# Attention's value product in float32 with 64 stationary columns on alternating halves of the array, in place of two float16 passes over split probabilities

## What was changed

`vals` becomes float32 with 64 columns. A turned unit is written once, in float32: ScalarE moves the even units, VectorE the odd ones, each with its own semaphore. The value product is one float32 matmul for each key tile; its 64 result rows go to partitions 0 to 63 or 64 to 127 of the bank, alternating, and the two halves are added as before. For the first chunk the upper half starts at column 128, so only the rest is added and the first 128 columns are copied.

```diff
--- before.py
+++ after.py
@@ -8,7 +8,6 @@
 F32 = mybir.dt.float32
 F32R = mybir.dt.float32r
 BF16 = mybir.dt.bfloat16
-F16 = mybir.dt.float16
 I32 = mybir.dt.int32
 ALU = mybir.AluOpType
 ACT = mybir.ActivationFunctionType
@@ -32,8 +31,6 @@
 RMS_EPS, LN_EPS = 1e-6, 1e-5
 SCORE_SCALE = float((NOPE + ROPE) ** -0.5)
 MASKED = -1e30
-PSCALE = 1024.0
-
 
 UNITS = [(i * P + P + CH - 1) // CH for i in range(NT)]
 FIRST = [sum(UNITS[:i]) for i in range(NT)]
@@ -162,7 +159,7 @@
         k_lo = alloc(att, "k_lo", [P, S], F32R)
         nq_hi = alloc(att, "nq_hi", [P, S], F32R)
         nq_lo = alloc(att, "nq_lo", [P, S], F32R)
-        vals = alloc(att, "vals", [P, NT, 2 * KVR], F16)
+        vals = alloc(att, "vals", [P, NT, KVR], F32)
         wq_hi = alloc(att, "wq_hi", [P, NH + 1, P], F32R)
         wq_lo = alloc(att, "wq_lo", [P, NH + 1, P], F32R)
         lsum = alloc(att, "lsum", [P, NT, 4], F32)
@@ -460,10 +457,7 @@
                     did(dve.tensor_scalar(kk[:, t, 0:KVR], z[:, t, QR:QR + KVR], rz[:, 1, t:t + 1], None, ALU.mult),
                         nk_ready if t % TPC == TPC - 1 else None)
                 own()
-                did(dve.tensor_copy(vals[:, cols, 0:KVR], kk[:, cols, 0:KVR]))
-                own()
-                did(dve.tensor_tensor(vals[:, cols, KVR:2 * KVR], kk[:, cols, 0:KVR], vals[:, cols, 0:KVR],
-                                      ALU.subtract))
+                did(dve.tensor_copy(vals[:, cols, :], kk[:, cols, 0:KVR]))
 
             def low_parts(c):
                 for k, (kind, hi, lo) in enumerate((("nT", nq_hi, nq_lo), ("kT", k_hi, k_lo))):
@@ -687,7 +681,7 @@
         oraw = sb("oraw", [KVR, S])
         tmp = sb("tmp", [KVR, CH])
         prob = sb("prob", [P, SBANKS, CH])
-        pt = [[sb(f"pt{b}{part}", [P, n, CH], F16) for part in ("hi", "lo")] for b, n in ((0, 12), (1, 16))]
+        pt = [sb(f"pt{b}", [P, n, CH]) for b, n in ((0, 12), (1, 16))]
         mx = sb("mx", [P, NT, 4])
         nm = sb("nm", [P, NT])
         l = sb("l", [P, NT])
@@ -706,8 +700,8 @@
         max_ready = sem("max_ready")
         exp_done = sem("exp_done")
         turned = sem("turned")
-        hi_ready = sem("pthi_ready")
-        lo_ready = sem("ptlo_ready")
+        even_moved = sem("even_moved")
+        odd_moved = sem("odd_moved")
         tmp_ready = sem("tmp_ready")
         l_chain = sem("l_chain")
         rl_ready = sem("rl_ready")
@@ -718,19 +712,18 @@
 
             return h * per_head + k
 
-        def transposed(v, part):
+        def transposed(v):
 
             i, n = TILE_OF[v % NU], width(v) // P
             j0, r = (v % NU - FIRST[i]) * TPC, i % TPC
-            return pt[(i // TPC) % 2][part][:, j0:j0 + n, r * P:(r + 1) * P]
+            return pt[(i // TPC) % 2][:, j0:j0 + n, r * P:(r + 1) * P]
 
         def turned_bank(v):
             return wbank[BANK[("t", v)]][:, 0:width(v)].rearrange("p (j q) -> p j q", q=P)
 
 
-        parked = [pt[0][part][:, TPC:12, :].rearrange("p (k e) n -> p k (e n)", e=2).bitcast(F32)
-                  for part in range(2)]
-        first_y = [y] + [parked[0][:, k, :] for k in range(3)]
+        parked = pt[0][:, TPC:12, :]
+        first_y = [y] + [parked[:, k, :] for k in range(3)]
 
         def parts(eng, chain, c, taken, base, y=y, yc=yc, ys=ys, before=None):
 
@@ -754,6 +747,14 @@
         def outputs(c):
             return wbank[BANK[("o", c)]]
 
+        def wait_moved(eng, h, v):
+
+            eng.wait_ge((even_moved, odd_moved)[v % 2], after(h, NU // 2, v // 2 + 1))
+
+        def low_from(c):
+
+            return 0 if c else P
+
         ident_in = g["ident_in"]
         wgi, wdi, sg, sdn, s_ffn = (g[k] for k in ("wgi", "wdi", "sg", "sdn", "s_ffn"))
         block = ctx.enter_context(nc.Block())
@@ -766,7 +767,7 @@
                 if last and (kind == "q" or kind == "t" and n >= NU):
                     return
                 if kind == "t":
-                    pe.wait_ge(lo_ready, after(h, NU, n + 1))
+                    wait_moved(pe, h, n)
                 elif kind == "q":
                     pe.wait_ge(q_taken, after(h, NC, NC + n + 1))
                 else:
@@ -798,13 +799,19 @@
             def values(h, c, at_end=False):
 
                 last = FIRST[TPC * c + 3] + UNITS[TPC * c + 3] - 1
-                pe.wait_ge(lo_ready, after(h, NU, last + 1))
-                bank_free(h, ("o", c), at_end)
-                for j in range(TPC * (c + 1)):
-                    q0 = max(0, j - TPC * c) * P
-                    for part in range(2):
-                        ins = pe.matmul(outputs(c)[:, q0:CH], vals[:, j, :], pt[c % 2][part][:, j, q0:CH],
-                                        start=(j == 0 and part == 0), stop=(j == TPC * c + TPC - 1 and part == 1))
+                kind, n = BEFORE[("o", c)]
+                if kind == "t" and not (at_end and n >= NU):
+                    last = max(last, n)
+                else:
+                    bank_free(h, ("o", c), at_end)
+                wait_moved(pe, h, last - 1)
+                wait_moved(pe, h, last)
+                full = TPC * c
+                for j in range(full + TPC):
+                    q0 = max(0, j - full) * P
+                    half = j % 2 if j < full + 2 else (j + 1) % 2
+                    ins = pe.matmul(outputs(c)[half * KVR:(half + 1) * KVR, q0:CH], vals[:, j, :],
+                                    pt[c % 2][:, j, q0:CH], start=(j < 2), stop=(j >= full + 2))
                 ins.then_inc(pv_done, 1)
 
             def step(h, v, last=False):
@@ -857,16 +864,22 @@
                     dve.tensor_reduce(nm[:, i:i + 1], mx[:, i, 0:UNITS[i]], AX_X, ALU.max,
                                       negate=True).then_inc(max_ready, 1)
 
-            def low_parts(h, v):
-                dve.wait_ge(hi_ready, after(h, NU, v + 1))
-                dve.scalar_tensor_tensor(out=transposed(v, 1), in0=turned_bank(v), scalar=PSCALE,
-                                         in1=transposed(v, 0), op0=ALU.mult, op1=ALU.subtract).then_inc(lo_ready, 1)
+            def move_odd(h, v):
+                if v % 2 == 0:
+                    return
+                dve.wait_ge(turned, after(h, NU, v + 1))
+                if starts_chunk(v) or starts_chunk(v - 1):
+                    dve.wait_ge(pv_done, after(h, NC, chunk_of(v) + 1))
+                dve.tensor_copy(transposed(v), turned_bank(v)).then_inc(odd_moved, 1)
 
             def take_outputs(h, c):
                 dve.wait_ge(on_ready, after(h, NC, c + 1))
                 dve.wait_ge(tmp_ready, after(h, NC, c + 1))
-                dve.scalar_tensor_tensor(out=oraw[:, c * CH:(c + 1) * CH], in0=outputs(c)[0:KVR, :], scalar=1.0 / PSCALE,
-                                         in1=tmp[:, :], op0=ALU.mult, op1=ALU.add).then_inc(o_taken, 1)
+                q0 = low_from(c)
+                if q0:
+                    dve.tensor_copy(oraw[:, c * CH:c * CH + q0], outputs(c)[0:KVR, 0:q0])
+                dve.tensor_tensor(oraw[:, c * CH + q0:(c + 1) * CH], outputs(c)[0:KVR, q0:CH], tmp[:, q0:CH],
+                                  ALU.add).then_inc(o_taken, 1)
 
             def step(h, v, last=False):
                 if v == SUMS_EARLY:
@@ -875,11 +888,11 @@
                     dve.tensor_reduce(l[:, 0:12], lsum[:, 0:12, :], AX_X, ALU.add).then_inc(l_chain, 1)
                 maxima_last = place(v)[1] in MAXIMA_LAST.get(place(v)[0], [])
                 if maxima_last and not (last and v >= NU):
-                    low_parts(h, v)
+                    move_odd(h, v)
                 for n in ahead(LEAD_M, v, last):
                     maximum(h, n)
                 if not maxima_last and not (last and v >= NU):
-                    low_parts(h, v)
+                    move_odd(h, v)
                 if v == SUMS_LATE:
                     dve.wait_ge(exp_done, after(h, NU, NU))
                     dve.tensor_reduce(l[:, 12:NT], lsum[:, 12:NT, :], AX_X, ALU.add).then_inc(l_chain, 1)
@@ -928,18 +941,20 @@
 
                 act.wait_ge(pv_done, after(h, NC, 2 + c + 1))
                 act.wait_ge(o_taken, after(h, NC, 1 + c))
-                act.activation(tmp[:, :], outputs(c)[KVR:P, :], ACT.Copy, scale=1.0 / PSCALE).then_inc(tmp_ready, 1)
-
-            def high_parts(h, v):
+                q0 = low_from(c)
+                act.activation(tmp[:, q0:CH], outputs(c)[KVR:P, q0:CH], ACT.Copy).then_inc(tmp_ready, 1)
+
+            def move_even(h, v):
+                if v % 2:
+                    return
                 act.wait_ge(turned, after(h, NU, v + 1))
-                if starts_chunk(v):
-
+                if starts_chunk(v) or starts_chunk(v - 1):
                     act.wait_ge(pv_done, after(h, NC, chunk_of(v) + 1))
-                act.activation(transposed(v, 0), turned_bank(v), ACT.Copy, scale=PSCALE).then_inc(hi_ready, 1)
+                act.activation(transposed(v), turned_bank(v), ACT.Copy).then_inc(even_moved, 1)
 
             def step(h, v, last=False):
```

(4 more changed lines are left out.)

## The program it belongs to

```python
# adaLN block: x is (1, 2048, 256); 16 heads, NOPE 128, ROPE 64, VD 128, latent widths QR 128 and KVR 64
h = _layernorm(x) * (1 + ca) + sa
norm_q = rmsnorm(h @ W_cq, q_scale)
norm_kv = rmsnorm(h @ W_ckv, kv_scale)                    # (2048, 64), the same for all heads
q_nope, q_rope = norm_q @ W_dq_nope, norm_q @ W_dq_rope   # per head
k_nope, value = norm_kv @ W_dk_nope, norm_kv @ W_dv
scores = jnp.einsum('bhqd,bhkd->bhqk', query, key) * scale
scores = jnp.where(causal, scores, -1000000000.0)
attn = jax.nn.softmax(scores, axis=-1)
out = jnp.einsum('bhqk,bhkd->bhqd', attn, value)
x = x + ga * (out @ W_o)
h = _layernorm(x) * (1 + cb) + sb
x = x + gb * ffn(h)        # gated, 704 hidden, weights dequantized from integers
```

## The kernel as it stood

| | before |
|---|---|
| time, median of 3 runs (lowest to highest) | 1274.09 us (1271.69 to 1274.36) |
| profiled execution: its own time, span | 1269.91 us, 1268.1 us |
| busy TensorE matmul, share of span | 1183.7 us, 93% |
| busy TensorE weight load | 876.5 us, 69% |
| busy VectorE | 938.7 us, 74% |
| busy ScalarE | 858.2 us, 68% |
| busy GpSimd | 588.6 us, 46% |
| of ScalarE: `pt0hi` writes (L938), x256 | 129.2 us |
| of VectorE: `pt0lo` writes (L862), x256 | 143.7 us |
| 600 to 800 us: TensorE, VectorE, ScalarE busy | 195.85, 156.97, 155.74 us |
| granted TensorE clock, 150 to 1000 us | 1.00 |

### One profiled run, no edit

The page is one execution under the profiler, slowest core; times in us unless marked ns, Lnnn a source line. Parts: engine busy times, 40 slices in busy tenths (PEclk is TensorE's granted clock), DMA queues, the critical chain, the costliest instruction groups (busy, mean ns, idle before and its releaser), DMA issues. The chain is left out here.

```text
span 1268.1 us, 23091 instructions
## 1 busy us (share of the span) xinstructions
PE 1183.7 (93%) x6874; PEld 876.5 (69%) x6874; DVE 938.7 (74%) x1979; ACT 858.2 (68%) x2208; POOL 588.6 (46%) x511
## 2 busy tenths in 40 slices
PE   5849999999999999999999999999999998499997
PEld 5737676767676767676767676767676766387786
DVE  4888786868686868686868686868777777566664
ACT  2638686868686868686868686868777777254221
POOL 2537464646565656555646474646565540100000
PEclk8879999999999999999999999999999999799999
DMA  9220010100000000000010101010101010560000
GB/s 261 67 70 1 2 33 12 21 17 17 17 17 17 17 17 17 17 17 17 17 25 8 33 0 33 0 33 0 33 0 33 0 34 1 147 218 1 18 17 33
DMA packets 23163, 42.37 MB, mean 33 GB/s; under 512 B 5921, under 2 KB 15777, under 8 KB 20705
## 3 DMA queue, kind: packets, MB, share of 16 engines
q1 hardware_dynamic: 22496, 39.16, 11.5%
q0 software_dynamic: 640, 2.88, 0.8%
HBM read 31.42 MB, written 10.62 MB: 33 GB/s over the span
## 5 line engine op out<-in xcount | busy, mean ns | idle before, releaser
L924 ACT ACTIVATE prob<-scores,nm 128x512 f32<-128x512 f32 (+3 forms) x640 | 397.3, 630 | 37.4 <-DVE nm L857 27.6
L854 DVE TENSOR_REDUCE mx<-scores 128x1 f32<-128x512 f32 (+2 forms) x576 | 346.4, 615 | 52.5 <-PE scores L796 51.3
L818 PE MATMUL work<-ident,prob 128*128 128x128 f32 x2176 | 331.1, 275 | 19.0 <-DVE oraw L868 12.0
L818 PEld LDWEIGHTS work<-ident,prob 128*128 128x128 f32 x2176 | 250.5, 141 | 90.0 <-issue 31.8
L792 PE MATMUL scores<-k_hi,q_hi 128*128 128x512 f32 (+3 forms) x640 | 274.5, 429 | 6.2 <-DVE q_lo L752 6.2
L938 ACT ACTIVATE pt1hi<-work 128x512 f16<-128x512 f32 (+3 forms) x384 | 208.1, 548 | 99.9 <-PE work L818 98.5
L796 PE MATMUL scores<-k_hi,q_lo 128*128 128x512 f32 (+3 forms) x640 | 253.7, 396 | 0.0
L862 DVE SCALAR_TENSOR_TENSOR pt1lo<-work,pt1hi 128x512 f16<-128x512 f32 (+3 forms) x384 | 231.4, 617 | 14.9 <-ACT pt1hi L938 14.6
L793 PE MATMUL scores<-k_lo,q_hi 128*128 128x512 f32 (+3 forms) x640 | 234.1, 366 | 0.0
L740 POOL TENSOR_TENSOR yc<-y,cosr 64x512 f32<-64x512 f32 x60 | 76.9, 1282 | 335.7 <-ACT y L947 335.7
L862 DVE SCALAR_TENSOR_TENSOR pt0lo<-work,pt0hi 128x512 f16<-128x512 f32 (+3 forms) x256 | 143.7, 582 | 80.7 <-ACT pt0hi L938 80.7
(11 more groups left out here) (210 smaller groups left out, 1659.6 us busy)
## 6 DMA issues: line engine op xcount, KB each, us to landing
cosr<-rl_scratch SPq DMA_DIRECT2D x16, 512.0 KB, 4.7
ot_scratch<-sinr SPq DMA_DIRECT2D x16, 512.0 KB, 4.2
ot<-ot_scratch SPq DMA_DIRECT2D x16, 512.0 KB, 8.8
xs<-in_L_attn_x_dram SPq DMA_DIRECT2D x4, 512.0 KB, 14.7
xn<-in_L_attn_W_o_dram SPq DMA_DIRECT2D x1, 2048.0 KB, 8.3
x<-in_L_attn_x_dram SPq DMA_DIRECT2D x1, 2048.0 KB, 12.7
out_dram<-res SPq DMA_DIRECT2D x4, 512.0 KB, 2.9
z<-in_L_attn_W_dq_nope_dram POOLq DMA_DIRECT2D x1, 1024.0 KB, 7.2
```

What stands on the lines that cost most here:

```text
L818: ins = pe.transpose(wbank[BANK[("t", v)]][:, k * P:(k + 1) * P], prob[:, v % SBANKS, k * P:(k + 1) * P], ident[:, :])
L854: dve.tensor_reduce(mx[:, i, k:k + 1], b, AX_X, ALU.max).then_inc(unit_max, 1)
L924: act.activation(prob[:, v % SBANKS, 0:n], sbank[v % SBANKS][:, 0:n], ACT.Exp, bias=nm[:, i:i + 1], accum_out=lsum[:, i, k:k + 1]).then_in ...
```

## Measured

Faster: a run takes 1.2% less time than it did.

| | before | after |
|---|---|---|
| time, median (lowest to highest) | 1272.89 us (1270.84 to 1274.36) | 1256.79 us (1256.34 to 1257.11) |
| span of the profiled execution | 1268.1 us | 1254.6 us |
| busy TensorE matmul | 1183.7 us | 1180.7 us |
| busy VectorE | 938.7 us | 775.0 us |
| busy ScalarE | 858.2 us | 730.0 us |

The changed kernel is faster by 1.2%: ratio 0.9877, 95% interval 0.9861 to 0.9894, or 16 us. The forecast was 1244 us.

What follows compares the result with a forecast made beforehand. The prediction took TensorE, busy 195.85 of 200 us in the attention loop, to set the pace. With the value product's cost net near zero and 30 us of waits recovered, 1274 - 30 = 1244 us, range 1215 to 1285.

Steps and rivals of the forecast that it cites:

- TensorE paces the loop, and the movers' load sets its short waits: Attention loop: TensorE busy 195.85 of 200 us, waiting in short stalls for VectorE and ScalarE (the movers), each near 156.
- 30 us of waits recovered: TensorE's waits before the transposes: 30 us taken as recovered by halving the writes of ScalarE and VectorE.
- a bound of 43 us of idle time before the transposes: Matmuls idle 16.0 us and weight loads 18.0 us for exponentials in 800 us, taken as 43 us over sixteen heads.
- A bank free after one write instead of two in series: Banks of turned units: each comes free after one write, which shortens TensorE's waits; part of the 30 us.
- The product's cost nets out near zero: Value product: 16 us saved over 16 heads against 6 to 19 us given back at 64 products.
- 16 us were to be saved: Value product's streaming: 0.42 us a key tile in place of 0.45, 1 us a head, 16 us over 16 heads.
- Entering and leaving half-array work: Borders of the value product: 0.1 to 0.3 us lost at each of 64 products, 6 to 19 us.
- The way to a slower kernel: Value product: halves overlap less over many 512-column tiles, adding 57 us, for about 1300 us; slower had chance 0.16.

## Looking back

### Why the prediction was right, and where its sum was off

The forecast was 1244 us, range 1215 to 1285, with faster at 0.78; the kernel took 1256.79 us against 1272.89 us. The direction was right, and the gain was 16 us, not the 30 us of the forecast.

The main cause of the outcome: each turned unit of probabilities is written once in place of twice, by ScalarE and VectorE in turn, which takes 164 us of busy time from VectorE and 128 us from ScalarE, and TensorE, the engine that sets the pace, waits less for them. With this alone, the value product left as two float16 passes that both stream the one part, the kernel took 1240.08 us, 32 us less than before; its precision is lower, as the low part is left out. The float32 product on half the array is no part of the gain: with it, and the two writes in series put back, the kernel took 1286.1 us, 14 us more than before. 14 less 32 is -18, close to the -16 us measured, so the two parts add up to within 2 us.

Point by point:

- TensorE paces the loop, and the movers' load sets its short waits. Right. A round of the loop over heads went from 62.01 us to 60.21 us with the single write alone. The places that gave it back were waits for banks: before the third chunk's projection the distance fell from 0.80 to 0.23 us, at two transposes from 0.39 to 0.11 us.
- 30 us of waits recovered. The total held, 32 us, but by luck. It was picked inside a bound of 43 us of idle time before the transposes, which added that of matmuls and that of weight loads. These overlap, and a weight load's wait overstates the cost: before the projection the load waited 0.84 us where the distance between the matmuls' starts grew by 0.57 us. And only 18 us of the gain came before transposes; 12 us came before projections, which the bound left out. The waits for exponentials, 18 of its 34 us in 800 us, hardly fell: 15.4 us in the changed kernel.
- A bank free after one write instead of two in series as the reason. Half of the mechanism. With the float32 product and one write by ScalarE freeing the bank, and VectorE given an equal load behind it, the kernel took 1282.83 us, only 3 us less than with the bank held through both writes (1286.1 us): the waits for banks went, 12 us of them before projections, but 13 us came back as waits for exponentials before scores. Without that pass on VectorE it took 1273.3 us, 10 us less again, and with the writes shared between the engines 1256.79 us, 16 us less again. So an early release pays only if the work that stands ahead in the two in-order queues falls too. For ScalarE's queue the last step and its timeline show this; for VectorE's the 10 us are its load and its place behind ScalarE's write together, which no run tells apart.
- The product's cost nets out near zero. This is the step that failed, and it took half the gain. 16 us were to be saved, from a start distance of 0.23 us read off one pair of float16 passes. That pair stands at the start of a product; inside one a pass costs 0.216 us. Over a head the passes cost 14.51 us, 0.43 us a key tile and not 0.45, and the float32 product costs 14.37 us, 0.42 us a tile as forecast: 2 us saved over 16 heads. Entering and leaving half-array work was put at 6 to 19 us, and it is at the upper end: the distance between starts is longer by 0.09 us before the product and by 0.15 and 0.05 us behind it, 0.29 us for each of 64 products, 19 us. Net 17 us slower, as the distance between 1256.79 and 1240.08 us shows.
- The way to a slower kernel was that the two halves overlap less over long products. They overlap in full: their matmuls start 7 ns apart and a pair takes 0.43 us. When all the work for one half was issued ahead of the other's, the kernel took 1419.2 us, 162 us more than the changed kernel. The Trainium skill, in "TensorEngine Tiling (Array Packing)", Key Properties, says that tiles of the array work independently and in parallel, and that changing the tiling mode drains the engine. The first agrees with the 7 ns. The 0.29 us would fit the second, but no run here tells a drain from another cost of the border.

What stays open: how the 16 us between one write by ScalarE alone and the shared writes divide over the places. Against the changed kernel the one with all writes on ScalarE has longer distances at six places, by 0.1 to 0.45 us a round each, where TensorE waits for exponentials or for the outputs' sum; none was tried by itself.

### What to carry to other kernels

When an engine that is busy 98% of its time waits in short steps for two engines busy 78% of theirs, taking work out of their in-order queues is worth more than its place off the critical path suggests; freeing a bank early without that only moved the wait here (12 us went, 13 us came back). Undo each part of such a change by itself, as here +14 and -32 us were hidden in one -16 us. Price a stream by its start distances summed over a whole round, not by one pair, and price what stands at its borders: at 64 products, 0.29 us each came to more than eight times what the stream saved. Here the half-array float32 product cost as much per tile as two full-array float16 passes; its use is that it needs one write of the operand.

### What the runs showed of the hardware

- Two matmul records for opposite halves of the array start 7 ns apart, and records for the second half started ahead of ones of the first half that stand earlier in the program: with one half's work issued first, the 128-column records at 626.312 and 626.421 us are the first half's last tile, and by the first of them eight 512-column records had started, of which the first half has only six. The Trainium skill, in "TensorE: Matmul & The Clock Gate", under "The mechanism", states that matmuls start and end in strict program order; by these records their starts do not when their halves differ, and the measurement decides. (The ends in the profile are modelled and show nothing here.)
- A float32 operation of VectorE over 128x512 with both inputs in SBUF took 1036 ns on the mean in the loop, and its longest run took 1778 ns; with one input in PSUM, in the kernel with two writes in series, it took 682 ns. Where both inputs were in SBUF, GpSimd's 128x512 addition, 1275 ns before, took 1519 ns.

```profile
L865 DVE SCALAR_TENSOR_TENSOR pt<-pt 128x512 f32<-128x512 f32 x322 | 325.3, 1036 | 19.3 <-ACT pt L944 19.3
```

```profile
L741 POOL TENSOR_TENSOR q_hi<-y,zeros 128x512 fp32r<-128x512 f32 x46 | 69.9, 1519 | 3.6
```

  The Trainium skill, in "SBUF — State Buffer", "SBUF: two separate sides", says that a VectorE operation with two SBUF inputs and a GpSimd operation that reads SBUF exclude each other on a shared pair of ports. Both grew longer here, and the trace bears it out further: of the 322 VectorE operations in the first row above, the 118 during which GpSimd ran nothing took 685 ns on the mean (677 to 693), the 204 others 1239 ns (up to 1778). A VectorE reduction of the same size with its one input in SBUF took 680 ns whether GpSimd ran or not.
